# Moving the content remainder to VectorE, the value product ahead of the projection, and a set of DMAs to SyncE's queue, in a one-core attention and FFN layer

## The chip, the cores and the metric

The kernel runs on one core of a Trainium2 chip. A core has TensorE (PE) for matrix products, VectorE (DVE), ScalarE (ACT) and GpSimd (POOL) for work on elements, and SyncE (SP), which only issues DMAs. Every engine works through its own list of instructions in order; engines wait for each other by semaphores. The metric is the device time of one execution in microseconds.

## The reference, cut to what matters

```python
xn = layernorm(x)                                   # x: 8 x 256 x 512, fp32
c_q, c_kv = xn @ Wq_down, xn @ Wkv_down             # latent size 64
q_c, k_c, v_c = c_q @ Wq_up, c_kv @ Wk_up, c_kv @ Wv_up     # 128 heads of 4
q_r = (xn @ Wq_rope).reshape(b, s, 128, 64)         # 128 heads of 64
k_r = xn @ Wk_rope
scores = (q_c . k_c + q_r . k_r) / sqrt(68)
out = (softmax(scores) @ v_c).reshape(b, s, 512) @ Wo
g = silu(ffn(xn))                                   # 512 -> 1376 -> 512, with low-rank additions
return x + out * g
```

## The kernel before, in words

Most of the time goes to the attention. It runs over 16 groups of 8 heads, and in each group over 16 steps (`body(at, k)` for k = 0 to 15), each for two heads and two of the eight batch entries. The first and the last group are written out; the 14 between them are one hardware loop. fp32 precision comes from splitting an operand into a rounded part ("hi", fp32r, f16 or bf16) and the remainder ("lo").

What each engine does in body k, in its order:

- PE: the scores of step k-4 (`st`, 8 matmuls), the first row scores of step k-1 (`sx`, 4 matmuls, from which a maximum of each row is taken), and the projection of the queries of step k (12 matmuls of 512 columns, into the bank `pj` for even k and `ob` for odd k). The second row scores of step k-1 stand inside the projection. In every even body PE also runs `product(at, k-8)`: 32 short matmuls `ob<-pw,vb` that multiply the exponentials of two steps with the values, into `ob`. Since the projection of step k-1 lies in `ob` too, the product waits on `ql_done` until both query halves of step k-1 are out of it. In the kernel before, the product stands inside the projection, behind its first 3 matmuls (`if c == 1 ...`).
- ACT: the rounded queries of step k-1 (`slot<-ob` or `slot<-pj`), the exponentials of step k-4, their rounding; in bodies with k % 4 = 1 `content_hi`, which rounds a new block of key content; in bodies 13, 14, 15 and 0 a block of weights (`refill`).
- DVE: the query remainders of step k-1 (two `slot<-ob,slot` or `slot<-pj,slot`, counted by `ql_done`), then two reductions for row maxima (`mx<-sx`), with one remainder of exponentials (`pw<-pf,pw`) between them in even bodies.
- POOL: remainders of exponentials (three of four), the values' splitting (`planes` in bodies with k % 4 = 0, `kept_planes` with k % 4 = 3), the weights' remainder (`refill`), and in bodies with k % 4 = 2 `content_lo`: the remainder of the key content, one subtraction of 64 x 1024 elements.
- SP: DMAs that copy the content into the slots of step k (`load_content`), copy queries, store outputs, load values and weights.

In the last group, `tail` functions add loads and preparations for the FFN: `load_weights` issues its DMAs from ACT's queue, `sync_tail` from SP's. Three late stores of the first group (`LATE`) are issued by ACT. After the loop, `finish` runs the FFN and the output projection over four chunks.

Of the kernel before, what the change touches and what calls it, by code (L numbers as in the profile page):

```python
# [23 lines left out]
NBP = B // 2  # L24
# [605 lines left out]
def attention(nc, sb, sem, at_sems, passed, xh, xl, kc, krlh, c_in, probs, w_stage, wh, wl, wq_rope, w_staged, w_hi,  # L630
# [8 lines left out]
    with ctx:  # L639
# [129 lines left out]
        def sync(sp, head, tail):  # L769
# [35 lines left out]
            def body(at, k):  # L805
# [9 lines left out]
                if at.live(k - 1) and k <= STEPS:  # L815
                    copy_queries(at, k - 1)
                if at.last and k > STEPS:
                    if k < STEPS + 5:
                        store_o(at, 2 * k - 26)
                elif k % 2 and at.live(k - 9):  # L820
                    store_o(at, k - 9)
# [8 lines left out]
        def gpsimd(pool, head, tail):  # L830
# [4 lines left out]
            def body(at, k):  # L835
# [10 lines left out]
                if s == (3 if at.first and k < NS else 2) and k < STEPS and at.live(k - s + NS):  # L846
                    content_lo(at, k)
                if s == 0 and at.live(k - 4) and at.split(k - 4) and k - 4 < STEPS:
                    planes(at, k - 4)
# [16 lines left out]

            def content_lo(at, k):

                t = at.turn(k) + 1
                c = content[(k // NS + 1) % 2]  # L870
                hold(pool, passed, ct_hi, t + 1)
                if at.live(k - 5) and at.split(k - 5):
                    hold(pool, passed, lo_done[0][1], at.pairs(k - 5))
                if at.live(k - 4) and not at.split(k - 4):
                    hold(pool, passed, vx_ready, at.step(k) - 3)
                if k == 14:
                    hold(pool, passed, w_ready, NS * (at.g + 1) + 1)
                nc.gpsimd.tensor_tensor(c[:, 0:4:3, :], twice(c_in), c[:, 1:3, :], ALU.subtract).then_inc(ct_lo, 1)
                hold(pool, passed, ct_lo, t + 1)
# [63 lines left out]
        def scalar(act, head, tail):  # L943
# [4 lines left out]
            def body(at, k):  # L948
# [16 lines left out]
                if at.first:  # L965
                    for n in LATE.get(k, ()):
                        empty_tile(act, (NC - 1) * NE + n)
                    for n in LATE.get(k, ()):
                        store_tile(act, NC - 1, n)
# [77 lines left out]
        def vector(dve, head, tail):  # L1047
            def remainder(at, k):
# [12 lines left out]
            def body(at, k):  # L1061
                split = k % 2 == 0 and at.live(k - 5) and at.split(k - 5)
                if at.live(k - 1) and k <= STEPS:
# [18 lines left out]
        def tensor(pe, head, tail):  # L1082
# [85 lines left out]
            def project(at, k):  # L1168
# [9 lines left out]
                for c in range(KD):  # L1178
                    if c == 1 and k % 2 == 0 and at.live(k - 2 * NS):
                        product(at, k - 2 * NS)  # L1180
# [7 lines left out]
            def body(at, k):  # L1188
# [12 lines left out]
                if at.live(k - 1):  # L1201
                    row_scores(at, k - 1, 0)
                project(at, k)
# [26 lines left out]
def finish(nc, sb, at_sems, passed, sem, x_tok, xh, xl, lora, lora_raw, mk, ident, stored, s_dram, o_dram, r_dram, wo, w1qT, b1T, w3qT, b3T,  # L1230
# [165 lines left out]
    def load_weights(act, k):  # L1396
        if k in (2, 3, 6, 7):
# [4 lines left out]
            if k == 2:  # L1402
                act.wait_ge(b_zero, 1)
            act.dma_start(b13_rows[:, :, 0:FB], src.rearrange("p (i h f) -> p i h f", i=2, h=2)[:, :, half, :]
                         .unsqueeze(0).broadcast_to([LR // RANK, RANK, 2, FB])).then_inc(b_loaded, 16)
            for j in (0, 2) if half == 0 else (1,):
                lo = 3 * FB + 256 + 32 * j
                act.dma_start(b13_rows[:, j // 2, 352:352 + PIECE[j]], src[:, lo:lo + PIECE[j]]
                             .unsqueeze(0).broadcast_to([LR // RANK, RANK, PIECE[j]])).then_inc(b_loaded, 16)
        if k == 7:  # L1410
            act.wait_ge(ab2_zero, 1)
            for r in range(NR):
                act.dma_start(a2[0:FR[r], r, :, 0:RANK],
                             a2T.rearrange("(j p) n -> p j n", j=4)[128 * r:128 * r + FR[r], :, :]).then_inc(a2_loaded, 16)
        if k == 11:
            for r in range(NR):
                act.dma_start(w2_raw[r][0:FR[r]],
                             blocks(w2qT[128 * r:128 * r + FR[r], :])).then_inc(w2_loaded, 16)
        if k in (11, 13):
            act.wait_ge(ab2_zero, 2)  # L1420
            for j in range(2):
                row = 32 * (j + k - 11)
                act.dma_start(b2_raw[row:row + 3 * RANK], blocks(b2T).unsqueeze(0).broadcast_to([3, RANK, 4, 128])).then_inc(b2_loaded, 16)

    def sync_tail(sp, k):
# [9 lines left out]
        if k == 13:  # L1435
            sp.wait_ge(at_sems.proj_done, projected(11))
            sp.dma_start(wo_raw, wo.rearrange("(k p) n -> p k n", p=128)).then_inc(wo_loaded, 16)
        if k == 5:
            tiles_stored(sp, stored, range(NC * NE))
            for done in at_sems.lo_done[0] + at_sems.lo_done[1]:  # L1440
                sp.wait_ge(done, (NS * (NT - NBP) - SPLIT_FROM) // 2)
        if k in (5, 6, 8, 9):
            c = (5, 6, 8, 9).index(k)
            cs = slice(c * CH, (c + 1) * CH)
            sp.dma_start(s_raw[:, cs], s_dram[:, cs]).then_inc(s_loaded[c], 16)
        if k == 13:
# [3 lines left out]
            load_den(sp, 0)  # L1450
        if k == 16:
# [10 lines left out]
        if k == 17:  # L1462
            sp.wait_ge(recip, 1)
            store_recip(sp, 0)
# [120 lines left out]
    def act_tail(act, k, waiting=False):  # L1585
# [13 lines left out]
        load_weights(act, k)  # L1599
# [398 lines left out]
```

## Time and profile before

| what | us |
|---|---|
| median of 3 runs (lowest, highest) | 1931.89 (1930.65, 1934.33) |
| the profiled execution's own time | 1931.89 |
| its span, first to last instruction | 1929.8 |
| PE busy | 1862.6 (97%) |
| ACT, POOL, DVE busy | 1420.5, 1431.1, 1352.7 |
| mean granted TensorE clock, share of full speed | 0.992 |

The span is the time from the first to the last instruction of the profiled execution. Busy is the time in which an engine executes; matmuls overlap their neighbours, so a busy PE can still hold short gaps. In the loop's stretch, matmuls of 512 columns start every 0.23 us.

### The profile page before, as it was taken

To read this page: it belongs to the slowest core of one execution; us is meant where nothing else is said; L and a number is where in the kernel's file an instruction comes from. 1 tells how busy PE (TensorE), PEld (TensorE's weight loads), DVE (VectorE), ACT (ScalarE), POOL (GpSimd) and SP (SyncE) were. 2 spreads that over 40 slices of the span, in tenths; PEclk is the share of its full clock that TensorE was granted. 3 is DMA by queue.
4 is the path that set the end of the run, shared out by engine and by line. 5 is a ranking of instruction groups with operands and counts; after the bars stand their busy time and mean duration, and the time that the engine had idled before them with its cause. 6 is when DMAs were issued, how large, how long until landed. Compare 5 with 4: busy or idle time off the path is not lost.

```text
span 1929.8 us, 41469 instructions
## 1 busy us (share of the span) xinstructions
PE 1862.6 (97%) x12538; PEld 1474.3 (76%) x12538; DVE 1352.7 (70%) x1447; ACT 1420.5 (74%) x1948; POOL 1431.1 (74%) x1405
## 2 busy tenths in 40 slices
PE   8899999999999999999999999999999999888999
PEld 7677778878787877787878787887878787665666
DVE  8567667777777777777677777776777777567655
ACT  5558887888888888888888888888888887553222
POOL 5317888888888898889888988888888987105452
PEclk9999999999999999999999999999999999999999
DMA  8744444444444454545454444444454544655541
GB/s 250 234 85 111 102 108 103 104 106 105 110 105 110 96 116 97 115 96 116 97 117 98 107 106 108 104 105 108 101 113 101 114 97 107 147 138 168 159 146 57
DMA packets 186535, 225.23 MB, mean 117 GB/s; under 512 B 59710, under 2 KB 113758, under 8 KB 186462
## 3 DMA queue, kind: packets, MB, share of 16 engines
q1 hardware_dynamic: 178480, 221.30, 48.8%
q10 hardware_dynamic: 8006, 3.30, 0.7%
q8 instruction: 27, 0.44, 0.1%
q14 instruction: 22, 0.18, 0.0%
HBM read 61.26 MB, written 35.65 MB: 50 GB/s over the span
## 4 chain that ended last, share of the span: by engine, by line
PE 67%; SPq 15%; DMA 6%; DVE 5%; issue 5%; ACT 1%; DVEq 0%; ACTq 0%
PE st L1150 18%; PE pj L1184 14%; PE ob L1184 14%; PE sx L1163 10%; PE ob L1116 5%; SPq L755 3%; SPq L751 3%; DMA slot<-kx 3%; DMA slot<-kc 3%; SPq L798 2%; SPq L749 2%; SPq L128 1%; PE ap L1890 1%; SPq L773 1%; PE zp L1939 1%
## 5 line engine op out<-in xcount | busy, mean ns | idle before, releaser
L1058 DVE TENSOR_REDUCE mx<-sx 128x4 fp32r<-128x1024 f32 x512 | 626.9, 1224 | 362.6 <-PE sx L1163 359.9
L860 POOL TENSOR_TENSOR pw<-pf,pw 128x1024 f16<-128x1024 f32 x348 | 748.0, 2163 | 156.1 <-ACT pw L1038 128.4
L1029 ACT ACTIVATE pf<-st 128x1024 f32<-128x1024 f32 x464 | 445.8, 1010 | 2.8
L1150 PE MATMUL st<-slot,k 128*128 128x512 f32 x1024 | 408.7, 399 | 2.6 <-issue 2.6
L1150 PE MATMUL st<-slot,krlh 128*128 128x512 f32 x1024 | 402.2, 393 | 0.0
L1163 PEld LDWEIGHTS sx<-k,slot 88*128 88x128 f32 x2048 | 312.0, 190 | 106.9 <-DMA slot<-kc 30.4
L1163 PE MATMUL sx<-k,slot 88*128 88x256 f32 x2048 | 335.5, 286 | 41.2 <-DMA slot<-kc 29.4
L1038 ACT ACTIVATE pw<-pf 128x1024 f16<-128x1024 f32 x348 | 354.7, 1052 | 11.7
L1067 DVE TENSOR_TENSOR slot<-pj,slot 64x512 fp32r<-64x512 f32 x256 | 176.5, 689 | 108.0 <-ACT slot L960 102.8
L960 ACT ACTIVATE slot<-ob 64x512 fp32r<-64x512 f32 x256 | 151.8, 593 | 127.9 <-PE ob L1184 124.5
L1150 PEld LDWEIGHTS st<-slot,k 128*128 128x128 f32 x1024 | 192.6, 188 | 56.0 <-issue 3.4
L1150 PEld LDWEIGHTS st<-slot,krlh 128*128 128x128 f32 x1024 | 193.2, 189 | 37.4
L1184 PE MATMUL pj<-xh,wh 128*128 128x512 f32 x512 | 215.3, 421 | 0.0
L1184 PE MATMUL ob<-xl,wh 128*128 128x512 f32 x512 | 204.6, 400 | 0.0
L1184 PE MATMUL ob<-xh,wh 128*128 128x512 f32 x512 | 204.4, 399 | 0.0
L1184 PE MATMUL ob<-xh,wl 128*128 128x512 f32 x512 | 202.7, 396 | 0.0
L1184 PE MATMUL pj<-xl,wh 128*128 128x512 f32 x512 | 202.5, 396 | 0.0
L1184 PE MATMUL pj<-xh,wl 128*128 128x512 f32 x512 | 200.5, 392 | 0.0
L1067 DVE TENSOR_TENSOR slot<-ob,slot 64x512 fp32r<-64x512 f32 x256 | 176.5, 689 | 17.8 <-ACT slot L960 3.1
L1051 DVE TENSOR_TENSOR pw<-pf,pw 128x1024 f16<-128x1024 f32 x116 | 186.3, 1606 | 0.0
L960 ACT ACTIVATE slot<-pj 64x512 fp32r<-64x512 f32 x256 | 151.5, 592 | 47.1 <-PE pj L1184 43.8
L1009 ACT ACTIVATE o_sb<-ob 128x256 f32<-128x256 f32 x128 | 49.3, 385 | 102.4 <-PE ob L1116 102.4
(244 smaller groups left out, 2643.4 us busy)
## 6 DMA issues: line engine op xcount, KB each, us to landing
slot<-slot SPq DMA_DIRECT2D x256, 256.0 KB, 3.0
k<-kc SPq DMA_DIRECT2D x256, 128.0 KB
w_stage<-in_Wq_rope SPq DMA_DIRECT2D x64, 256.0 KB, 4.4
o_scratch<-o_sb SPq DMA_DIRECT2D x256, 64.0 KB
c_scratch<-stage SPq DMA_DIRECT2D x32, 256.0 KB, 2.9
c_in<-c_scratch SPq DMA_DIRECT2D x128, 64.0 KB, 2.8
k<-kc SPq DMA_DIRECT2D x128, 48.0 KB
k<-kx SPq DMA_DIRECT2D x128, 48.0 KB
```

The source lines that it names most:

```text
L751: sp.dma_start(k1[64:KC, s, :, :].bitcast(F32), c[32 + 8 * s:40 + 8 * s, 0:3, :].bitcast(F32)).then_inc(ct_in[s], 16)
L860: nc.gpsimd.tensor_tensor(pw[:, s, kt, 1], pf[:, 2 * odd + kt], pw[:, s, kt, 0], ALU.subtract).then_inc(lo_done[kt][odd], 1)
L960: nc.scalar.activation(slot1[0:64, (k - 1) % NS, e, :, :], bank(k - 1)[64 * e:64 * e + 64, :].rearrange("p (a n) -> p a n", a=2), ACT.Copy ...
L1029: nc.scalar.activation(dst, st[:, kt], ACT.Exp, scale=SCALE).then_inc(exp_done, 1)
L1038: nc.scalar.activation(pw[:, k % NS, kt, 0], pf[:, 2 * odd + kt], ACT.Copy).then_inc(hi_done[kt][odd], 1)
L1051: nc.vector.tensor_tensor(pw[:, k % NS, 1, 1], pf[:, 3], pw[:, k % NS, 1, 0], ALU.subtract).then_inc(lo_done[1][1], 1)
L1058: nc.vector.tensor_reduce(mx[:, p, lo:lo + 4], sx[:, :, :].rearrange("p a (b k) -> p (a b) k", b=2), axis=AX.X, op=ALU.max).then_inc(red_d ...
L1067: nc.vector.tensor_tensor(slot2[64:128, s, e, :, :], bank(k - 1)[64 * e:64 * e + 64, :].rearrange("p (a n) -> p a n", a=2), slot1[0:64, s, ...
L1116: last = nc.tensor.matmul(ob[j:j + m, s // 2, :], v_part, p, start=(s % 2 == 0 and kt == 0 and not part), stop=(s % 2 == 1 and kt == 1 and ...
L1150: last = nc.tensor.matmul(st[:, kt, h, :].rearrange("p (e n) -> p e n", e=PH), kk, q[:, s, :, h, :], start=(n == 0), stop=(n == 1))
L1163: last = nc.tensor.matmul(sx[:, h, qt * S:(qt + 1) * S], slot1[0:KC, s, half, h, qt * 128:qt * 128 + 128], k1[0:KC, s, h, :], start=True, ...
L1184: last = nc.tensor.matmul(bank(k), w[:, s, c, :], xx[:, c, ts], start=(c == 0 and n == 0), stop=(c == KD - 1 and n == 2))
```

## The change

It does five things.

1. `content_lo` moves from POOL to DVE. It stands at the head of DVE's body (k % 4 = 2; k = 3 for the first one), ahead of the query remainders.
2. `planes` moves on POOL from bodies with k % 4 = 0 to the place where `content_lo` was, two bodies later.
3. `product(at, k-8)` moves on PE from behind the first 3 matmuls of the projection to ahead of it, directly behind the first row scores.
4. The stores of the first group's late tiles move from ACT's queue to SP's.
5. In the last group all DMAs of `load_weights` move from ACT's queue to SP's; the load of `s_raw` now stands ahead of the loads of `w1`; the load of the first denominators moves from body 13 to 11, their reciprocal on DVE from body 16 to inside body 12 (behind the query remainders, ahead of the row maxima), and its store from body 17 to 14.

```diff
 sync body:
+                if at.first:
+                    for n in LATE.get(k, ()):
+                        store_tile(sp, NC - 1, n)
 gpsimd body:
-                if s == (3 if at.first and k < NS else 2) and k < STEPS and at.live(k - s + NS):
-                    content_lo(at, k)
-                if s == 0 and at.live(k - 4) and at.split(k - 4) and k - 4 < STEPS:
-                    planes(at, k - 4)
+                if s == 2 and at.live(k - 6) and at.split(k - 6):
+                    planes(at, k - 6)
-            def content_lo(at, k):
...
-                nc.gpsimd.tensor_tensor(c[:, 0:4:3, :], twice(c_in), c[:, 1:3, :], ALU.subtract).then_inc(ct_lo, 1)
 scalar body:
-                    for n in LATE.get(k, ()):
-                        store_tile(act, NC - 1, n)
 vector:
+            def content_lo(parity, t):
+                c = content[parity % 2]
+                dve.wait_ge(ct_hi, t + 1)
+                nc.vector.tensor_tensor(c[:, 0:4:3, :], twice(c_in), c[:, 1:3, :], ALU.subtract).then_inc(ct_lo, 1)
 vector body:
                 split = k % 2 == 0 and at.live(k - 5) and at.split(k - 5)
+                if k % NS == (3 if at.first and k < NS else 2) and k < STEPS and at.live(k - k % NS + NS):
+                    content_lo(k // NS + 1, at.turn(k) + 1)
                 if at.live(k - 1) and k <= STEPS:
 tensor, project and body:
                 for c in range(KD):
-                    if c == 1 and k % 2 == 0 and at.live(k - 2 * NS):
-                        product(at, k - 2 * NS)
...
                     row_scores(at, k - 1, 0)
+                if k % 2 == 0 and at.live(k - 2 * NS):
+                    product(at, k - 2 * NS)
                 project(at, k)
 the tails of the last group:
-    def load_weights(act, k):
...
+    def sync_tail(sp, k):
+        if k == 5:
+            tiles_stored(sp, stored, range(NC * NE))
...
+        if k in (5, 6, 8, 9):
...
+            sp.dma_start(s_raw[:, cs], s_dram[:, cs]).then_inc(s_loaded[c], 16)
         if k in (2, 3, 6, 7):
...
-            act.dma_start(b13_rows[:, :, 0:FB], src.rearrange("p (i h f) -> p i h f", i=2, h=2)[:, :, half, :]
+            sp.dma_start(b13_rows[:, :, 0:FB], src.rearrange("p (i h f) -> p i h f", i=2, h=2)[:, :, half, :]
...
-        if k == 13:
+        if k == 11:
             sp.wait_ge(at_sems.ct_lo, NT)
             for q in range(2):
                 sp.wait_ge(at_sems.o_stored[q], 32 * (NT - 3))
             load_den(sp, 0)
+        if k == 14:
+            sp.wait_ge(recip, 1)
+            store_recip(sp, 0)
...
-        load_weights(act, k)
...
+            if k == 12:
+                dve.wait_ge(den_loaded, 16)
+                nc.vector.reciprocal(den1[0][:, :], den1[0][:, :]).then_inc(recip, 1)
             if k == 16:
                 weight_o_lo(dve, 0)
             return
-        if k == 16:
-            dve.wait_ge(den_loaded, 16)
-            nc.vector.reciprocal(den1[0][:, :], den1[0][:, :]).then_inc(recip, 1)
```

How the instructions stand on PE in body 2 of the loop, from the first row scores (`sx`) on, before:

```order
L1163 MATMUL sx<-k,slot 128x256 [waits ct_in1,qh_done]
L1163 MATMUL sx<-k,slot 128x256 x3
L1172 REGISTER_ALU
L1184 MATMUL pj<-xh,wh 128x512 [waits w_ready]
L1184 MATMUL pj<-xl,wh 128x512
L1184 MATMUL pj<-xh,wl 128x512
L1091 REGISTER_ALU [waits vx_ready,exp_done]
L1099 REGISTER_ALU [waits lo_done10,lo_done11,lo_done01,lo_done00]
L1116 MATMUL ob<-pw,vb 26x256 [waits ql_done]
L1116 MATMUL ob<-pw,vb 26x256 x31
```

and at the same place in the changed kernel:

```order
L1155 MATMUL sx<-k,slot 128x256 [waits ct_in1,qh_done]
L1155 MATMUL sx<-k,slot 128x256 x3
L1083 REGISTER_ALU [waits vx_ready,exp_done]
L1091 REGISTER_ALU [waits lo_done10,lo_done11,lo_done01,lo_done00]
L1108 MATMUL ob<-pw,vb 26x256 [waits ql_done]
L1108 MATMUL ob<-pw,vb 26x256 x31
L1164 REGISTER_ALU
L1174 MATMUL pj<-xh,wh 128x512 [waits w_ready]
```

The product (`ob<-pw,vb`), with its wait on `ql_done`, now stands 3 projection matmuls earlier.

On DVE, from the two row maxima of body 1 into body 2 of the loop, before:

```order
L1058 TENSOR_REDUCE mx<-sx 128x4 [waits smax_done]
L1056 REGISTER_ALU
L1058 TENSOR_REDUCE mx<-sx 128x4 [waits smax_done]
L1066 ISA
L1067 TENSOR_TENSOR slot<-ob,slot 64x512 [waits qh_done] x2
```

and now:

```order
L1048 TENSOR_REDUCE mx<-sx 128x4 [waits smax_done]
L1046 REGISTER_ALU
L1048 TENSOR_REDUCE mx<-sx 128x4 [waits smax_done]
L1035 ISA
L1036 TENSOR_TENSOR kx<-c_in,kx 64x2x512 [waits ct_hi]
L1058 ISA
L1059 TENSOR_TENSOR slot<-ob,slot 64x512 [waits qh_done] x2
```

The content remainder (`kx<-c_in,kx`) has come between the row maxima and the two query remainders that `ql_done` counts.

On DVE in body 12 of the last group, the changed kernel has this (`sl` is a remainder of the FFN's input; before, the same rows stood there without the reciprocal):

```order
L1059 TENSOR_TENSOR slot<-ob,slot 64x512 [waits qh_done] x2
L1678 TENSOR_TENSOR sl<-s_raw,sh 128x512 [waits sh_done] x2
L1681 RECIPROCAL den_0<-den_0 128x512 [waits den_loaded]
L1048 TENSOR_REDUCE mx<-sx 128x4 [waits smax_done] x2
L1059 TENSOR_TENSOR slot<-pj,slot 64x512 [waits qh_done] x2
```

The reciprocal, and its wait for the load of the denominators, now stands ahead of the row maxima.

## Rows read from the trace of the kernel before

**Rows 1.** Busy time by stretch, the loop and a piece of the last group.
```profile
core 0: us, PE busy (x) PEld busy (x) DVE busy (x) ACT busy (x) POOL busy (x), PEclk, DMA share, GB/s
178.00:1640.00 1462.00, 1436.64 (x10175) 1153.36 (x10174) 1048.52 (x1031) 1205.79 (x1602) 1260.34 (x1203) 1.00 0.48 106
1684.00:1693.00 9.00, 7.38 (x30) 6.14 (x31) 3.67 (x5) 2.30 (x4) 0.00 (x0) 0.81 0.65 157
```

**Rows 2.** Waits of PE: for whom, us in total, times, longest.
```profile
PE ob L1116 <- DVE slot L1067: 0.7, 1, 0.7
```

**Rows 3.** Timeline of PE, body 10 of a middle group: start, duration, instruction.
```profile
955.42 0.40 PE L1184 MATMUL pj<-xh,wh 128*128 128x512 f32 x1
...
956.21 1.05 PE L1116 MATMUL ob<-pw,vb 128*26 128x256 f16 x32
...
957.53 0.40 PE L1184 MATMUL pj<-xl,wh 128*128 128x512 f32 x1
```

**Rows 4.** Timeline of DVE, the same place.
```profile
952.62 1.22 DVE L1058 TENSOR_REDUCE mx<-sx 128x4 fp32r<-128x1024 f32 x1 [1.33 <-PE sx L1163]
953.94 1.41 DVE L1067 TENSOR_TENSOR slot<-ob,slot 64x512 fp32r<-64x512 f32 x2
```

**Rows 5.** Timeline of POOL, the same place.
```profile
951.89 2.15 POOL L860 TENSOR_TENSOR pw<-pf,pw 128x1024 f16<-128x1024 f32 x1 [0.18 <-POOL pw L857]
954.22 2.39 POOL L878 TENSOR_TENSOR kx<-c_in,kx 64x1024 fp32r<-64x1024 f32 x1 [0.18 <-POOL pw L860]
958.96 2.15 POOL L860 TENSOR_TENSOR pw<-pf,pw 128x1024 f16<-128x1024 f32 x1 [2.35 <-ACT pw L1038]
```

**Rows 6.** Groups by line on DVE: count, busy us, mean ns, idle before.
```profile
L1051 DVE TENSOR_TENSOR pw<-pf,pw 128x1024 f16<-128x1024 f32 x116 | 186.3, 1606 | 0.0
L555 DVE TENSOR_TENSOR kc<-c_in,kc 64x1024 fp32r<-64x1024 f32 x1 | 1.2, 1222 | 0.2 <-ACT kc L458 0.2
```

**Rows 7.** Timeline, last group, body 10, where DVE has an extra instruction.
```profile
1673.91 0.95 DVE L1707 TENSOR_TENSOR xl<-x_raw,xh 128x768 fp32r<-128x768 f32 x1
1674.89 1.41 DVE L1067 TENSOR_TENSOR slot<-ob,slot 64x512 fp32r<-64x512 f32 x2
...
1676.44 1.93 PE L1116 MATMUL ob<-probs,va 128*26 128x256 f32 x32
```

**Rows 8.** Timeline, POOL and DVE both in subtractions, body 2.
```profile
905.94 2.37 POOL L878 TENSOR_TENSOR kx<-c_in,kx 64x1024 fp32r<-64x1024 f32 x1 [0.18 <-POOL pw L860]
...
906.64 2.76 DVE L1051 TENSOR_TENSOR pw<-pf,pw 128x1024 f16<-128x1024 f32 x1
```

**Rows 9.** Timeline of DVE, ACT, POOL and PE, from body 13 into body 14.
```profile
977.75 1.22 DVE L1058 TENSOR_REDUCE mx<-sx 128x4 fp32r<-128x1024 f32 x1 [1.32 <-PE sx L1163]
...
978.05 0.63 ACT L1043 ACTIVATE wh<-w_stage 128x512 fp32r<-128x512 f32 x1
...
978.86 1.29 POOL L923 TENSOR_TENSOR wl<-w_stage,wh 128x512 fp32r<-128x512 f32 x1
...
980.55 0.40 PE L1184 MATMUL pj<-xh,wh 128*128 128x512 f32 x1
```

**Rows 10.** Timeline of DVE and PE, body 12.
```profile
966.37 1.41 DVE L1067 TENSOR_TENSOR slot<-ob,slot 64x512 fp32r<-64x512 f32 x2
...
967.85 0.40 PE L1184 MATMUL pj<-xh,wh 128*128 128x512 f32 x1
```

**Rows 11.** Timeline, first group: late stores on ACT's queue, PE's wait for content.
```profile
83.06 0.83 ACTq L321 DMA_DIRECT2D v_scratch<-stage  x2
...
91.06 0.71 PE L1163 MATMUL sx<-k,slot 88*128 88x256 f32 x4 [3.70 <-DMA slot<-kc]
```

**Rows 12.** Timeline, last group: the wait for `s_raw`, PE behind it, the reciprocal.
```profile
1652.81 0.63 ACT L1603 ACTIVATE sh<-s_raw 128x512 fp32r<-128x512 f32 x1 [4.82 <-DMA s_raw<-s_scratch]
...
1654.63 0.71 PE L1163 MATMUL sx<-k,slot 88*128 88x256 f32 x4 [3.75 <-ACT slot L960]
...
1731.81 3.34 DVE L1694 RECIPROCAL den<-den 128x512 f32<-128x512 f32 x1
```

**Rows 13.** Timeline of PE: two waits for content, one in the loop, one in the last group.
```profile
899.17 0.74 PE L1163 MATMUL sx<-k,slot 88*128 88x256 f32 x4 [1.45 <-DMA slot<-kc]
...
1685.62 0.71 PE L1163 MATMUL sx<-k,slot 88*128 88x256 f32 x4 [2.52 <-DMA slot<-kc]
```

More of the change, by code:

```diff
@@ L865, in body @@
                     refill(at.g, 3)
-            def content_lo(at, k):
[L869 to L877, printed above, removed]
-                nc.gpsimd.tensor_tensor(c[:, 0:4:3, :], twice(c_in), c[:, 1:3, :], ALU.subtract).then_inc(ct_lo, 1)
-                hold(pool, passed, ct_lo, t + 1)
             def whole(at, k):
@@ L1394, in load_num_part @@
                      .rearrange("g e q r n -> (g e q) r n")).then_inc(loaded, 16)
-    def load_weights(act, k):
+    def sync_tail(sp, k):
+        if k == 5:
+            tiles_stored(sp, stored, range(NC * NE))
+            for done in at_sems.lo_done[0] + at_sems.lo_done[1]:
+                sp.wait_ge(done, (NS * (NT - NBP) - SPLIT_FROM) // 2)
+        if k in (5, 6, 8, 9):
+            c = (5, 6, 8, 9).index(k)
+            cs = slice(c * CH, (c + 1) * CH)
+            sp.dma_start(s_raw[:, cs], s_dram[:, cs]).then_inc(s_loaded[c], 16)
         if k in (2, 3, 6, 7):
@@ L1402, in load_weights @@
             if k == 2:
-                act.wait_ge(b_zero, 1)
-            act.dma_start(b13_rows[:, :, 0:FB], src.rearrange("p (i h f) -> p i h f", i=2, h=2)[:, :, half, :]
+                sp.wait_ge(b_zero, 1)
+            sp.dma_start(b13_rows[:, :, 0:FB], src.rearrange("p (i h f) -> p i h f", i=2, h=2)[:, :, half, :]
                          .unsqueeze(0).broadcast_to([LR // RANK, RANK, 2, FB])).then_inc(b_loaded, 16)
@@ L1407, in load_weights @@
                 lo = 3 * FB + 256 + 32 * j
-                act.dma_start(b13_rows[:, j // 2, 352:352 + PIECE[j]], src[:, lo:lo + PIECE[j]]
+                sp.dma_start(b13_rows[:, j // 2, 352:352 + PIECE[j]], src[:, lo:lo + PIECE[j]]
                              .unsqueeze(0).broadcast_to([LR // RANK, RANK, PIECE[j]])).then_inc(b_loaded, 16)
[L1410 to L1425, printed above, removed]
         if k in (5, 9):
@@ L1434, in sync_tail @@
             sp.dma_start(raw[:, 2, 352:352 + PIECE[2]], src[:, 3 * FB + 320:4 * FB]).then_inc(w13_loaded[w], 16)
-        if k == 13:
[L1436 to L1446, printed above, removed]
+        if k == 11:
             sp.wait_ge(at_sems.ct_lo, NT)
@@ L1450, in sync_tail @@
             load_den(sp, 0)
+        if k == 14:
+            sp.wait_ge(recip, 1)
+            store_recip(sp, 0)
+        if k == 13:
+            sp.wait_ge(at_sems.proj_done, projected(11))
+            sp.dma_start(wo_raw, wo.rearrange("(k p) n -> p k n", p=128)).then_inc(wo_loaded, 16)
+        if k == 7:
+            sp.wait_ge(ab2_zero, 1)
+            for r in range(NR):
+                sp.dma_start(a2[0:FR[r], r, :, 0:RANK],
+                             a2T.rearrange("(j p) n -> p j n", j=4)[128 * r:128 * r + FR[r], :, :]).then_inc(a2_loaded, 16)
+        if k == 10:
+            for r in range(NR):
+                sp.dma_start(w2_raw[r][0:FR[r]],
+                             blocks(w2qT[128 * r:128 * r + FR[r], :])).then_inc(w2_loaded, 16)
+        if k in (11, 13):
+            sp.wait_ge(ab2_zero, 2)
+            for j in range(2):
+                row = 32 * (j + k - 11)
+                sp.dma_start(b2_raw[row:row + 3 * RANK], blocks(b2T).unsqueeze(0).broadcast_to([3, RANK, 4, 128])).then_inc(b2_loaded, 16)
         if k == 16:
@@ L1462, in sync_tail @@
         if k == 17:
-            sp.wait_ge(recip, 1)
-            store_recip(sp, 0)
             sp.wait_ge(at_sems.mrow_in[1], 16 * NT)
```

## The prediction, written before the changed kernel was run

> **What bounds the kernel now.** I read the busy times by stretch first. In the loop (178 to 1640 us) PE is busy for 1436.6 of 1462 us at full clock, POOL for 1260, ACT for 1206, DVE for 1049 [rows 1]. So PE sets the pace, and about 25 us of idle time is all that any other engine could give back there. The waits of PE come next: on DVE's query remainders its product waited once in the whole run, for 0.7 us [rows 2]. The reader should take from this that a change can help only by removing PE work, and this one removes none: it reorders it. The question is whether it makes PE wait, so I then read the timelines of the engines around one product.
>
> In body 10 of a middle group the first row scores are over where the projection starts, at 955.42. Its three matmuls take 0.69 us (0.23 each), and the product starts at 956.21, 0.10 later than a gapless PE would [rows 3]. DVE reduces from 952.62 to 953.84, and its two query remainders run from 953.94 to 955.35 [rows 4]. The product needs the second one, and it has 0.86 us in hand. The change spends this reserve twice: it takes the three matmuls away from in front of the product, and puts an instruction in front of the remainders.
>
> **The cost of the content remainder on DVE.** The same operation, 64 x 1024 fp32, has run once on DVE: 1.22 us; on POOL it takes 2.39 [rows 5, 6]. In body 10 of the last group DVE has an extra subtraction just there. It starts at 1673.91, the remainders follow 0.03 behind its end and finish at 1676.30, and the product starts at 1676.44, 0.14 behind them [rows 7]. I use these distances, and start the extra instruction 0.08 before the reduction's end, since DVE's neighbours overlap by that much.
>
> Body with k % 4 = 2: reduction ends 953.84, content remainder 953.76 to 954.98, query remainders 955.01 to 956.42, product at 956.56. Without any wait it would start at 955.42 + 0.10 = 955.52. PE loses 1.04 us, and nothing behind it is shortened, because the same matmuls follow. How often: products start with body 8 of the first group, and the content of the last turn is not made in the last group, so there are 2 + 14 x 4 + 3 = 61 such bodies with a product. 15 of them are bodies 14 (below), 46 are not: 46 x 1.04 = 47.8 us.
>
> **Blocking by POOL.** Where a POOL subtraction was running (905.94 to 908.31), DVE's subtraction of SBUF operands took 2.76 us instead of about 1.2: it ended 1.09 after POOL did [rows 8]. Over all 116 of them the mean is 1606 ns, some 0.38 above the 1.22 of the unblocked one [rows 6]. The new instruction is of this kind, so it can be blocked. In body 10 POOL ends its `pw` at 954.04 [rows 5], and since the product and the exponentials' rounding behind it move forward by the 0.7 us of three matmuls, I expect it to end before 953.76; then POOL starts on the short instructions of `planes`. Bounds 0 and 0.38 for each; I take 0.1, nearer to zero, because POOL's conflicting instructions are short there: 46 x 0.1 = 4.6 us.
>
> Body 14 is different. ACT's weight block ends at 978.68, and POOL's `wl` starts behind it, at 978.86, for 1.29 us; DVE is free at 978.97 - 0.08 = 978.89 [rows 9]. If POOL is first, by 0.03 to 0.2 us, DVE ends at about 980.15 + 1.09 = 981.24, the remainders at 982.68, and the product starts at 982.82 where it could start at 980.65: 2.17 us. If DVE is first, it is 1.1. I take 2.0: 15 x 2.0 = 30 us.
>
> **The product's move alone.** In bodies with k % 4 = 0 the remainders end at 967.78 and the row scores at 967.85 [rows 10]. With the 0.14, the product starts at 967.92, no later than the 967.95 of a gapless order. The waits ahead of it now stand behind short matmuls and could cost up to 0.2 us more, 62 times; the content wait that often follows one body later would take up part of it. Bounds 0 and 12 us, I take 0. `planes` leaves bodies 0 and takes the place of `content_lo` in bodies 2, where POOL had idled 2.35 us for ACT [rows 5]; it costs nothing, and if that cover were gone, its 2.5 us would delay `pw`, which has two bodies of reserve.
>
> The GPSIMD Engine Reference of the Trainium skill ("Engine selection") sends a two-input elementwise operation to VectorE, at about half the time. By it alone the move would save 61 x (2.39 - 1.22) = 71 us; it would be right if POOL's time were on the path, and rows 1 and 5 say that it is not.
>
> **First group.** The late stores took 0.83 us a pair on ACT's queue. On SP's they stand ahead of the content copies for which PE already waits 3.70 us [rows 11]. Bounds 0 and 3 us; I take 1.
>
> **Last group.** ACT waited 4.82 us for `s_raw`, and PE 3.75 us for ACT [rows 12]. `s_raw` now goes out ahead of three larger loads, so this wait should shrink or go, and with it what a slower clock cost behind it (at most the 1.7 us of rival C): -5 us. Against it stand 3.34 us of reciprocal ahead of a reduction that PE's second row scores need [rows 12], and some 15 more DMAs on SP, where each can push a content copy back: +5 us together. Bounds -6 and +8, I take 0.
>
> **Sum**, on the profiled execution's own 1931.9 (1929.8 of span and 2.1 around it, equal to the median of the runs): 47.8 + 4.6 + 30 + 0 + 1 + 0 = 83.4, so 2015 us.
>
> **The rivals.**
>
> A. POOL's load was pacing the loop (the other side). POOL is busy 86% of the loop, more than ACT, and loses 2.39 us in every fourth body. If its lateness were behind PE's waits for content, the change would give back up to the 25 us of PE idle, and about 5 in the last group: 1931.9 - 15 = 1917 at half of it. It decides if DVE's extra instruction is hidden, which needs at least 1.04 us of reserve in front of the product. Against it: the 2.35 us of POOL idle behind the very instruction, and that PE's idle stands in front of DMAs. Chance 0.05.
>
> B. Blocking is usual, not rare. If the new instruction meets POOL as often as `pw` on DVE does, it costs 0.38 instead of 0.1: 46 x 0.28 = 13 more, 2028 us. For it: `planes` starts on POOL at just the time when DVE wants the port. Chance 0.20.
>
> C. The clock. Behind a wait of 2.52 us in the last group the granted clock was 0.81 of full over 9 us, which is about 1.7 us lost; behind a wait of 1.45 us in the loop it stayed at 1.00 [rows 1, 13]. The new wait of body 14, about 2 us, lies between. If it acts like the longer one, 15 x 1.7 = 26 more: 2041 us. The shorter ones should do nothing. Chance 0.12.
>
> D. DVE gets in ahead of POOL in body 14: 15 x (2.0 - 1.1) = 13.5 less, 2002 us. Chance 0.16.
>
> E. Nothing of note: PE's product does not depend on `ql_done` as I read it, or the wait is hidden. 1932 us, or 1927 with the last group's gain. Chance 0.02.
>
> **How the numbers follow.** My own case has 0.45. It, B, C and D make 0.93, all slower. Their ends, with the last group's -6 to +8 and the unhidden 12 us of waits, give 1988 to 2048 for 8 in 10. What a measurement can tell from no change is about 0.2%, 4 us. Faster 0.05, same 0.02, slower 0.93.
>
> **What the changed profile would show.** PE's waits should have a line of the product for DVE's `slot` with 46 entries of near 1 us and 15 near 2, where there was one. DVE should show 63 more instructions `kx<-c_in` and `kc<-c_in` of 1.2 us, longer where POOL runs; POOL's busy time falls by 63 x 2.39 = 150 us and its waits grow by more. In bodies with k % 4 = 0 the product should follow the row scores within 0.1 to 0.2 us. Each group of the loop should grow by 3 x 1.14 + 2.0 = 5.4 us. If PE's waits for DVE add up to under 20 us, my reading of the order on DVE is wrong. If the loop has grown by over 110 us, look at the granted clock and at DVE's mean duration of the new instruction.

## The result and the profile after

| | before | after |
|---|---|---|
| median of 3 runs (lowest, highest), us | 1931.89 (1930.65, 1934.33) | 2035.25 (2030.65, 2039.58) |
| the profiled execution's own time, us | 1931.89 | 2042.96 |
| its span, us | 1929.8 | 2041.1 |
| mean granted TensorE clock | 0.992 | 0.981 |

The change makes the kernel slower by 103 us: a ratio of 1.0532, 95% interval 1.0492 to 1.0573. The forecast was 2015 us, with a range of 1988 to 2048. The profiled execution of the changed kernel lies 7.7 us above its median, so what is read from its trace adds up to 111 us, not 103.

The waits of PE, first rows (engine, line and operation, what it waited for: us in total, times, longest). They answer to [rows 2]:

```profile
PE ob L1108 <- DVE slot L1059: 81.8, 64, 2.2
PE sx L1155 <- DMA slot<-kc: 29.0, 18, 3.3
PE sx L1155 <- DVE mx L1048: 8.6, 3, 7.9
PE sx L1155 <- DMA slot<-kx: 6.7, 5, 2.3
```

The first row is the product's wait for the query remainders. Where there was one of 0.7 us, there are now 64 with 81.8. The busy times of the page: POOL lost 147 us (1431.1 to 1283.6), where 150 were forecast; DVE grew by 48 only, since its own 116 remainders of exponentials fell from a mean of 1606 ns to 1215, the time of an unblocked one (45 us less, worth nothing here). PE's busy time grew by 24.4 us (1862.6 to 1887.0) for the same 12538 matmuls, which is a first sign of a slower clock.

```profile
PE 1887.0 (92%) x12538; PEld 1506.3 (74%) x12538; DVE 1400.7 (69%) x1510; ACT 1422.0 (70%) x1948; POOL 1283.6 (63%) x1342
```

To see where the 111 us come in, I follow the same instructions through both traces: the product in body 0 of the loop's first group, the one in body 0 of the last group, and the last product. In the timeline (start, duration, engine, line, operation, idle before and its releaser) they are, before:

```profile
175.96 1.05 PE L1116 MATMUL ob<-pw,vb 128*26 128x256 f16 x32
1605.23 1.05 PE L1116 MATMUL ob<-pw,vb 128*26 128x256 f16 x32
1747.81 1.93 PE L1116 MATMUL ob<-probs,va 128*26 128x256 f32 x32 [1.16 <-ACT probs L1029]
```

and after:

```profile
177.30 1.05 PE L1108 MATMUL ob<-pw,vb 128*26 128x256 f16 x32
1703.88 1.05 PE L1108 MATMUL ob<-pw,vb 128*26 128x256 f16 x32
1855.60 3.42 PE L1108 MATMUL ob<-probs,va 128*26 128x256 f32 x32 [3.46 <-ACT probs L1014]
```

So the start grew by 1.3 us, the loop of 14 groups by 97.3 (1429.3 to 1526.6), the last group by 9.1 (142.6 to 151.7), and the rest by 3.5 (182.0 to 185.5).

Now one turn of the loop. Four products one after another in bodies with k % 4 = 2 start at 898.52 (body 10, wait 1.02), 925.74 (body 14), 955.09 (body 2 of the next group, 1.02) and 981.59 (body 6, 1.17). The one of body 14, with matmuls behind it:

```profile
925.74 1.06 PE L1108 MATMUL ob<-pw,vb 128*26 128x256 f16 x32 [1.97 <-DVE slot L1059]
926.73 0.72 PE L1174 MATMUL pj<-xh,wh 128*128 128x512 f32 x1
927.24 0.63 PE L1174 MATMUL pj<-xl,wh 128*128 128x512 f32 x1
927.67 0.63 PE L1174 MATMUL pj<-xh,wl 128*128 128x512 f32 x1
929.38 1.03 PE L1155 MATMUL sx<-k,slot 88*128 88x256 f32 x4
```

What released it, on DVE, and POOL beside it:

```profile
922.07 2.17 DVE L1036 TENSOR_TENSOR kc<-c_in,kc 64x1024 fp32r<-64x1024 f32 x1
924.28 1.41 DVE L1059 TENSOR_TENSOR slot<-ob,slot 64x512 fp32r<-64x512 f32 x2
921.88 1.29 POOL L910 TENSOR_TENSOR wl<-w_stage,wh 128x512 fp32r<-128x512 f32 x1 [0.28 <-ACT wh L1028]
```

The content remainder starts 0.19 us behind POOL's `wl` and takes 2.17 instead of 1.22 us; the product follows the remainders at once. This is the prediction's body 14 to a tenth: it had the remainder end 1.09 us behind POOL, and it is 1.07. What I had not put in the sum stands in the three `pj` rows: matmuls of 512 columns start every 0.43 us instead of 0.23. The view by stretches gives the granted clock, the third column from the right:

```profile
888.00:925.70 37.70, 34.70 (x226) 27.99 (x224) 27.42 (x27) 30.00 (x40) 28.83 (x28) 1.00 0.45 95
925.70:929.40 3.70, 3.66 (x39) 2.83 (x40) 2.36 (x2) 2.55 (x4) 1.70 (x3) 0.65 0.59 140
929.40:998.00 68.60, 64.71 (x455) 52.77 (x454) 47.37 (x48) 52.28 (x70) 49.06 (x52) 0.99 0.45 99
```

Behind its wait of 1.97 us PE ran the product at full clock still, then the projection matmuls and most of the row scores at 1.2 GHz (four `sx` matmuls in 1.03 us, where they take 0.64 to 0.75 otherwise), and then at 2.4 again. Thirteen of the loop's 14 groups have such a wait (1.94 to 2.15 us), and all 13 have the slow stretch behind it. In the first group of the loop the wait was 1.02 (product at 272.64), and there is none. From the product of body 14 to the next one are 13.98 us (925.74 to 939.72); in the first group, without the stretch, they are 12.43 (272.64 to 285.07), as from body 10 to 12 (1007.73 to 1020.15, 12.42). So a stretch costs 1.56 us. The Trainium skill, "TensorE: Matmul & The Clock Gate" (Part 1), says that the array has just the two levels of 1.2 and 2.4 GHz, chosen by how busy PE has been recently. These rows agree; which stalls are long enough is read here from the waits.

### The profile page after: what moved, and what is told of

Same layout as the page of the kernel before. It is cut to its first block, busy times and chain, and to the rows that moved or that the text cites. A ratio compares the mean times of both kernels' runs of the same rounds, so it can differ in the third digit from the quotient of the medians.

```text
span 2041.1 us, 41280 instructions
## 1 busy us (share of the span) xinstructions
PE 1887.0 (92%) x12538; PEld 1506.3 (74%) x12538; DVE 1400.7 (69%) x1510; ACT 1422.0 (70%) x1948; POOL 1283.6 (63%) x1342
## 4 chain that ended last, share of the span: by engine, by line
PE 53%; SPq 15%; DVE 10%; issue 10%; DMA 6%; ACT 1%; DVEq 0%; POOL 0%; ACTq 0%
PE pj L1174 14%; PE st L1142 11%; PE ob L1174 11%; PE sx L1155 8%; PE ob L1108 5%; DVE slot L1059 4%; SPq L755 3%; SPq L751 3%; DMA slot<-kx 3%; DMA slot<-kc 2%; SPq L798 2%; SPq L749 2%; SPq L128 1%; DVE kc L1036 1%; DVE kx L1036 1%
## 5 line engine op out<-in xcount | busy, mean ns | idle before, releaser
L1155 PEld LDWEIGHTS sx<-k,slot 88*128 88x128 f32 x2048 | 317.7, 194 | 112.0 <-DMA slot<-kc 30.7
L1155 PE MATMUL sx<-k,slot 88*128 88x256 f32 x2048 | 340.7, 289 | 46.2 <-DMA slot<-kc 29.0
L1174 PE MATMUL pj<-xh,wh 128*128 128x512 f32 x512 | 222.3, 434 | 0.0
L1174 PE MATMUL pj<-xl,wh 128*128 128x512 f32 x512 | 209.2, 409 | 0.0
L1174 PE MATMUL pj<-xh,wl 128*128 128x512 f32 x512 | 206.6, 404 | 0.0
L1108 PE MATMUL ob<-pw,vb 128*26 128x256 f16 x3712 | 123.0, 275 | 76.0 <-DVE slot L1059 76.0
L1108 PEld LDWEIGHTS ob<-pw,vb 128*26 128x26 bf16 x3712 | 85.2, 93 | 99.9 <-DVE slot L1059 85.2
```

What stands on the lines that cost most here:

```text
L1108: last = nc.tensor.matmul(ob[j:j + m, s // 2, :], v_part, p, start=(s % 2 == 0 and kt == 0 and not part), stop=(s % 2 == 1 and kt == 1 and ...
L1155: last = nc.tensor.matmul(sx[:, h, qt * S:(qt + 1) * S], slot1[0:KC, s, half, h, qt * 128:qt * 128 + 128], k1[0:KC, s, h, :], start=True, ...
L1174: last = nc.tensor.matmul(bank(k), w[:, s, c, :], xx[:, c, ts], start=(c == 0 and n == 0), stop=(c == KD - 1 and n == 2))
```

## The experiments

All times are medians beside runs of the kernel before on the same chip (1934 to 1936 us there); the ratio, with its 95% interval, is to these. The "loop" is the stretch between the two products named above, 1429.3 us before and 1526.6 after.

**1. The product's move alone.** On the kernel before:

```diff
 tensor, project:
-                    if c == 1 and k % 2 == 0 and at.live(k - 2 * NS):
-                        product(at, k - 2 * NS)
 tensor, body:
+                if k % 2 == 0 and at.live(k - 2 * NS):
+                    product(at, k - 2 * NS)
                 project(at, k)
```

> The kernel before with the product's move alone: the content remainder stays on POOL, the tails stay as they were. My theory, that only the extra instruction ahead of the query remainders makes the product wait: the remainders end at the row scores' end, so the product waits at most 0.1 us, no wait on DVE of over 0.3 us in the loop, a loop group of 102.0 us as before, 1932 us (up to 1944 if each of the 62 products in bodies with k % 4 = 0 loses 0.2). Rival, that the move spends a reserve and this by itself costs: with 0.69 us less ahead of it, the product of bodies with k % 4 = 2 waits some 0.7 us, about 43 us in all, 1975 us.

1933.7 us, 1.0003 [0.9987, 1.0018]; loop 1429.0. No product in the loop waits for DVE. The move by itself costs nothing.

**2. The remainder on DVE alone.** The content remainder and `planes` as in the change, the product behind three matmuls, the old tails.

> The kernel before with the content remainder on DVE (and the values' planes in its place on POOL), but the product still behind three matmuls of the projection, and the tails as before. The product then starts 1.27 us behind the row scores' start where nothing holds it; in the changed kernel it came 1.81 behind it in body 10 and about 2.75 in body 14. So my theory gives a wait of some 0.5 us in 46 bodies and 1.4 in 15: 44 us. For the clock there are two versions. If only a wait of about 2 us brings the slower clock, there is no half-speed stretch in each group and the time is 1976 us. If the slower clock comes with body 14's delay of whatever size, 13 x 1.5 = 20 more, 1996 us. Rival, that the three matmuls cover it all: 1932 us.

1972.85 us, 1.0209 [1.0182, 1.0236]; loop 1465.4, which is 36 more (forecast: 1976, or 1996 with slow stretches). A product of a body with k % 4 = 2 and one of a body 14:

```profile
873.60 1.05 PE L1107 MATMUL ob<-pw,vb 128*26 128x256 f16 x32 [0.32 <-DVE slot L1058]
900.11 1.06 PE L1107 MATMUL ob<-pw,vb 128*26 128x256 f16 x32 [1.35 <-DVE slot L1058]
901.43 0.40 PE L1175 MATMUL pj<-xl,wh 128*128 128x512 f32 x1
```

In the loop the waits are 0.32 to 0.58 us (one of 0.85) and in body 14 mostly 1.24 to 1.45, and behind these `pj` goes on at 2.4 GHz: the version without slow stretches holds. The one slow stretch of this loop stands behind a wait of 1.65 us for content. The two moves together cost more than their sum (1 and 40 us, against some 98 without the tails, experiment 3): the three matmuls had covered 0.7 us of each wait, and without them body 14's wait gets long enough for the slower clock.

**3. The remainder on DVE behind the second reduction.** The changed kernel with

```diff
 vector, body:
-                if k % NS == (3 if at.first and k < NS else 2) and ...:
-                    content_lo(k // NS + 1, at.turn(k) + 1)
                 if at.live(k - 1) and k <= STEPS:
...
                     maxima(at, k - 1, 1)
+                if k % NS == (3 if at.first and k < NS else 2) and ...:
+                    content_lo(k // NS + 1, at.turn(k) + 1)
```

> The changed kernel, with the content remainder on DVE behind the second reduction of its body instead of ahead of the query remainders. DVE idles 0.78 us there before the next remainders, and 1.3 us between the two reductions of the next body, so its 1.2 us fit. My theory (the place on DVE costs, not the engine): no product waits over 0.3 us, no half-speed stretch in the loop, a loop group of 102.0 us, and of the 111 us only the last group's and the FFN's part stays, about 4 to 8: 1938 us. Rival, that VectorE is the wrong engine for it wherever it stands (its reductions delay PE's second row scores): some 0.6 us in 61 bodies, 1970 us. Second rival, that the product's move costs by itself: over 1950 us, with waits of the product on DVE.

1938.14 us, 1.0026 [1.0004, 1.0047]; loop 1428.4, as before the change, with no wait of a product for DVE and no slow stretch in it. In this kernel, where PE waits 1.2 to 1.6 us for content once in each group anyway, the place on DVE costs and not the engine: some 98 of the 103 us hang on one instruction standing in front of the query remainders.

**4 and 5. Who is first in body 14.** The first attempt made POOL wait ahead of the wrong one of its four `wl` instructions (s == 1, which comes 6 us later); the second holds the right one:

```diff
 gpsimd, refill:
                 hold(pool, passed, w_hi, g * NS + s + 1)
+                if s == 0:
+                    hold(pool, passed, ct_lo, g * NS + 1)
```

> The changed kernel, with one wait added on POOL: the weights' remainder of body 14 waits until the content remainder on DVE is done, so DVE is first there. My theory: DVE's instruction takes 1.22 us there instead of 2.17, the product waits 1.1 us as in the other bodies, 15 x 1.0 = 15 us less; and the half-speed stretch behind it is gone in every group, another 13 x 1.5 = 20 us. Together 35 us below the changed kernel, 2000 us. Rival, that the slower clock has another cause (three waits of 1.1 us in a group, the work in bodies 13 to 0): the stretches stay and the time is 2020 us. Second rival, that POOL is only pushed back and delays something else: the weights' remainder comes 1.3 us later, with 6 us of reserve before the projection that needs it; if it hasn't, PE waits on it in body 1.

> The changed kernel with POOL held back at the right place: the first of the next group's four weights' remainders, which ran beside the content remainder of body 14, now waits until that one is done (the run before this one held back the second, which comes 6 us later, and changed nothing). Theory, that this neighbour lengthens DVE's instruction and that only a wait of the product of about 2 us is followed by the slower clock: the content remainder takes 1.2 to 1.4 us in body 14, the product waits 1.1, no half-speed stretch behind it in any group, 15 x 1.0 + 13 x 1.5 = 35 us less, 2000 us. Rival, that the clock falls there for something else than the length of this wait: the stretches stay, 2020 us. Second rival, that DVE's 2.17 us has another cause than POOL: nothing changes, 2037 us.

The first: 2037.21 us, 1.0545 [1.0515, 1.0576], the changed kernel again, since its edit didn't touch the neighbour. It still tells something: of the product's 13 waits of 1.96 us or more in the loop 11 were followed by a slow stretch and two were not (491.00, a wait of 2.03, and 1688.94).

The second: 2010.56 us, 1.0386 [1.0356, 1.0417], some 27 to 31 less than the changed kernel; loop 1491.4, 35 less. The waits and one body 14:

```profile
PE ob L1110 <- DVE slot L1061: 68.3, 64, 2.0
909.37 1.22 DVE L1038 TENSOR_TENSOR kc<-c_in,kc 64x1024 fp32r<-64x1024 f32 x1
910.77 1.27 POOL L912 TENSOR_TENSOR wl<-w_stage,wh 128x512 fp32r<-128x512 f32 x1 [1.85 <-DVE kc L1038]
912.08 1.05 PE L1110 MATMUL ob<-pw,vb 128*26 128x256 f16 x32 [1.01 <-DVE slot L1061]
913.40 0.40 PE L1176 MATMUL pj<-xl,wh 128*128 128x512 f32 x1
```

DVE's instruction takes 1.22 us, the wait is 1.01, and no group of the loop has a slow stretch. The waits fell by 13.5 us (81.8 to 68.3), and 13 stretches of 1.56 make the other 20 of the loop's 35. POOL as the neighbour and the clock behind the long wait are both shown. The Trainium skill's "Perfetto Trace Analysis" ("Optimizing Scalar/DVE Operations") warns that GpSimd and DVE share an SBUF read port, so that moving work between the two might not help. The 2.17 us beside POOL against 1.22 with POOL held back agree with it; that it is this port, no run here shows by itself, and with POOL held back over two thirds of the change's loss stay.

**6 and 7. The last group's part alone.** The kernel before with the new tails, and the same with the reciprocal and its store back in bodies 16 and 17:

```diff
 in the last group's vector tail, of 6 (7 undoes it):
+            if k == 12:
+                dve.wait_ge(den_loaded, 16)
+                nc.vector.reciprocal(den1[0][:, :], den1[0][:, :]).then_inc(recip, 1)
```

> The kernel before with only the last group's part of the change: the load_weights DMAs on SyncE's queue, s_raw ahead of w1, the denominators' load in body 11, the reciprocal inside body 12, its store in body 14. In the changed kernel the difference of the two traces fell by 5.6 us where the wait for s_raw had been and grew by 10.8 at the reciprocal, of which 4.0 came back later, and the FFN began 1.5 and went on 2 us slower. So I expect +3 us (0 to 8): 1937. Rival, that the last group's loss came from the product's waits there and the tails are neutral: 1934. Other rival, that s_raw's gain of 5 is whole and the reciprocal's wait is hidden when DVE has no content remainder: 1929.

> The kernel with only the last group's part of the change, but the reciprocal on DVE back in body 16 and its store in body 17. Theory: the 7.5 us that PE waits for a reduction behind the reciprocal (which itself waits for its load) are what the tails cost; PE's wait for DVE's reduction is under 1 us, and the time falls from 1.0042 of the kernel before to at or under 1.000, 1930 to 1935. Rival: the content copies that are pushed back by the 15 more DMAs on SyncE cost as much, and PE waits at the same place for a copy of the content: 1940.

1942.14 us, 1.0042 [1.0004, 1.008], and 1937.6, 1.0017 [1.0000, 1.0035]. The longest wait of each in the last group:

```profile
1705.98 1.23 PE L1163 MATMUL sx<-k,slot 88*128 88x256 f32 x4 [7.54 <-DVE mx L1058]
```

```profile
1705.20 1.20 PE L1163 MATMUL sx<-k,slot 88*128 88x256 f32 x4 [4.51 <-DMA slot<-kx]
```

At the same place PE waits for the reduction behind the reciprocal in the one and for a content copy in the other. The last groups take 144.4 and 141.2 us (142.6 before). In these two traces the reciprocal costs about 3 us and the copies take over the rest of its wait, but the intervals overlap (1 to 15 us slower, and 0 to 7). Experiment 3, which has the whole tails too, is slower by 1 to 9 us. So the tails cost a few us, and which part of them is not settled.

**8. `s_raw` first alone.** The kernel before with its four loads ahead of those of `w1`.

> The kernel before with only s_raw's loads ahead of those of w1 on SyncE. In the prediction this was worth 5 us: ScalarE's wait for s_raw (4.82) goes, PE's wait of 3.75 behind it too, and the slower clock with it: 1930. Rival, from the combined version, where a content copy was 4.1 us late at about this place: SyncE's queue is full there, the four loads only change places with the content copies behind them, and the wait changes its name: 1934, with a DMA wait on slot of 3 to 4 us where the wait for ScalarE was.

1934.21 us, 1.0000 [0.9983, 1.0018], as the rival had it. The wait of 3.75 us on ScalarE [rows 12] is gone, and this stands about where it was:

```profile
1656.61 0.71 PE L1163 MATMUL sx<-k,slot 88*128 88x256 f32 x4 [3.15 <-DMA slot<-kx]
```

SyncE issues there without a pause, from `s_raw` at 1646.58 over `w1` to the content copies at 1649.56 to 1652.33. The copies still stand behind all of these loads, and the wait changes its name.

**9. Content copies first.** The traces so far all had a wait of 1.2 to 1.7 us for a content copy once in each group (they are most of the 29.0 us in 18 of the waits' second row). SyncE's instructions ahead of it, in the kernel before:

```profile
892.69 0.41 SPq L782 DMA_DIRECT2D v_it<-v_scratch  x1
893.32 0.85 SPq L128 DMA_DIRECT2D c_in<-c_scratch  x2
894.37 0.53 SPq L749 DMA_DIRECT2D k<-kc  x1
894.95 0.81 SPq L751 DMA_DIRECT2D k<-kc  x1
895.81 1.36 SPq L755 DMA_DIRECT2D slot<-kc  x2
```

```diff
 sync, body, on the kernel before:
                     if k % NS == 0:
                         if k or not at.first:
                             content_split(sp, at, k)
-                        load_v(at, k)
-                        if at.live(k + NS):
-                            next_content(at, k)
                     if k > 1 or not at.first:
                         load_content(sp, at, k)
+                    if k % NS == 0:
+                        load_v(at, k)
+                        if at.live(k + NS):
+                            next_content(at, k)
```

> The kernel before with one reordering on SyncE in bodies with k % 4 = 0: the copies of the content into the slots stand ahead of the loads of the values and of the next content. In the trace of before PE waits 1.45 to 1.63 us for such a copy once in each of 14 groups, in body 1; SyncE issues values and next content from 892.69 to 894.2 and the copies behind them from 894.37 to 897.2. Theory, that the queue's order sets this wait: the copies go out 1.7 us earlier, the waits go, 14 x 1.5 = 21 us less: 1913. Rival, that the copies wait for something else (the stage of the weights ahead of them, the landing): 1934, the waits stay. Other rival, that the next content now comes too late for ScalarE's rounding in body 1, some 1.5 us a block: above 1934.

1899.57 us, 0.9823 [0.9805, 0.9841]: 1.8% faster than the kernel before, clear of the noise, and below the 1913 us that I expected. The waits for content, 35 us in 23 before, are down to 11.4 in 5, and only one of 0.2 us of them is in the loop:

```profile
PE sx L1164 <- DMA slot<-kc: 7.9, 4, 4.2
PE sx L1164 <- DMA slot<-kx: 3.5, 1, 3.5
```

The loop takes 1400.1 us, 29 less, where the waits account for 22 and one slow stretch for 1.6; the other 5 are spread over the groups, and I have no row for them.

**10, 11 and 12. VectorE on top of that.** All three have the copies first and the content remainder on DVE. In 10 it stands behind the second reduction, the product behind three matmuls, `s_raw` first; in 11 it stands between the two reductions of the next body, the product ahead; 12 is 10 with the product ahead and `s_raw` as before.

> A version meant to beat both: the kernel before with (a) the content copies ahead of the other loads on SyncE, (b) the content remainder on DVE behind the second reduction, the product left behind three matmuls, (c) s_raw ahead of w1 on SyncE, and nothing else of the change. (a) -21, (b) 0 (the run with the remainder behind the reduction had a clean loop), (c) -5: 1908 us. Rival, that (b) costs something by delaying DVE's reductions once the content waits no longer absorb it: 0.3 x 61 = 18 us more, 1926. It differs from the run with (a) alone by (b) and (c); if (a) alone is as fast, (b) and (c) are worth nothing.

> The kernel with the content copies first on SyncE (1900 us), and with the change's two parts on top in another form: the product ahead of the projection, and the content remainder on DVE between the two reductions of the next body (k % 4 = 3), where DVE idled 1.3 us. Theory: its 1.22 us fit in, no wait of the product and none for the reductions over 0.3 us; but PE sets the pace, so freeing POOL gives nothing: 1900 us, the same as without. Rival: where POOL blocks it, it takes up to 2.2 us, the second reduction is late and PE waits 0.5 us in 60 bodies, 1925 us, as in the combined version. Other rival: it comes too late for the content copies at the start of the next body, and the waits for content return, 1920 us.

> The combined version without s_raw's move and with the product ahead of the projection: content copies first on SyncE, content remainder on DVE behind the second reduction, product ahead. It tells why this place on DVE cost nothing in one kernel (1.0026) and 25 us in the other. Theory: the place of the product decides. With it ahead, POOL's pair of remainders starts 0.7 us earlier against DVE's reductions, its first half is over sooner, the content remainder takes some 1.55 us instead of 2.2 and the reduction behind it comes in time: no wait for a reduction in the loop, 1900 us. Rival: the order of SyncE's queue decides, because the waits for content had hidden it: 60 waits of 0.4 us for a reduction as in the combined version, 1930 us.

1936.5 us, 0.9999 [0.9988, 1.0010]; 1919.03, 0.9916 [0.9890, 0.9943]; 1909.53, 0.9874 [0.9841, 0.9907]. The theories had 1908, 1900 and 1900, and all are slower than 9. In 10 the blocking is back at another place: the waits, and DVE's content remainder of bodies 2 and 10 (count, busy, mean ns):

```profile
PE sx L1155 <- DVE mx L1048: 25.2, 60, 0.9
L1036 DVE TENSOR_TENSOR kx<-c_in,kx 64x1024 fp32r<-64x1024 f32 x32 | 70.8, 2211 | 1.0
```

and in 12:

```profile
PE sx L1155 <- DVE mx L1048: 3.4, 8, 0.7
L1036 DVE TENSOR_TENSOR kx<-c_in,kx 64x1024 fp32r<-64x1024 f32 x32 | 55.1, 1723 | 1.0
```

With the product ahead the instruction takes 1723 ns instead of 2211 and 25 us of waits go to 3.4: the product's place decides, as expected (12 also lacks the move of `s_raw`, worth nothing by experiment 8). In 10 POOL's pair of remainders starts 0.98 us ahead of DVE's instruction (960.98 and 961.96), which takes 2.26; in 12 it starts 1.66 ahead (947.68 and 949.34), and it takes 1.57. But 12 is still 10 us behind 9, of which its waits in the loop explain 3.6; the rest is open. In 11 the reductions are not late but the query remainders behind them are (the product waits 41 times, 17.9 us). So the theory that these places on DVE are free once PE is gapless is wrong: each of the three versions cost some 10 us or more.

## Why the prediction held, and the step that was mis-sized

The sum said 83.4 us; the median moved 103, the profiled execution 111. By its steps:

- **k % 4 = 2, 1.04 us each, and the blocking there:** the waits are 1.02 to 1.30. Of the loop's 56 waits of the product (81.8 us less 2.1 in the first and 6.0 in the last group: 73.7), 13 are the long ones (some 26.6), so the other 43 have a mean of 1.10. I had 1.14 with 0.1 of blocking. The instruction has a mean of 1.25 us in bodies 2 and 10 (`kx`, beside 1.22 unblocked) and takes mostly 1.36 to 1.51 in body 6, which is less than the 0.38 of rival B, so B is out.
- **Body 14, 2.0 us:** 1.94 to 2.15, but 13 of them instead of 15. In the first group DVE was first by 0.13 us, took 1.22, and POOL's `wl` took 2.24, which is rival D. In the loop's first group POOL was early instead: `wl` ran from 268.71 to 270.00 and DVE's instruction started at 269.92. Both waits were about 1.
- **The product's move, 0:** experiment 1 says 0. In bodies with k % 4 = 0 the product starts 0.57 us behind the start of the row scores there, and the same in the changed kernel.
- **The clock, left out of the sum:** this is the term that was mis-sized. The sum had 0 for it, and rival C had 26 us with a chance of 0.12. The clock cost 13 x 1.56 = 20 us, less the one stretch of the loop before. C was right, on top of my own case. That 83.4 and 20 make 2035, the measured median, is partly luck: the traces differ by 111 us, and the terms below are in that. The error was in reading [rows 13]. I had one wait of 1.45 us with a clock of 1.00 behind it and one of 2.52 with 0.81, and a new wait of about 2 between them, and gave C only 0.12. Nothing in those rows says that. With an expected wait midway between a harmless and a harmful one the chance is nearer a half, and 10 to 13 us belong in the sum. The trace of before had a nearer row too: the 1.00 of [rows 1] is rounded over 1462 us, and inside it, in the loop, this wait of 1.63 us is followed by matmuls at half the clock:

```profile
286.12 0.74 PE L1163 MATMUL sx<-k,slot 88*128 88x256 f32 x4 [1.63 <-DMA slot<-kc]
287.05 0.63 PE L1184 MATMUL ob<-xl,wh 128*128 128x512 f32 x1
287.47 0.63 PE L1184 MATMUL ob<-xh,wl 128*128 128x512 f32 x1
```

  The 12 waits of 1.45 to 1.57 us in that loop have no such stretch; the longest wait has one, and the new wait was expected to be longer still. The prediction's own sign, to look at the clock if the loop grew by over 110 us, did not go off: the loop grew by 97.3, with each group at 7.0 instead of 5.4.
- **Restarts:** 97.3 - 73.7 - 19 leaves some 5 us in the loop, and most of it stands at the 56 waits. Without a wait the product starts 0.57 us behind the start of the row scores; with a wait of 1.02 it is 1.65, and with 1.17 it is 1.81, so each delay is some 0.07 us longer than the wait. I had not reckoned with it.
- **First group, +1 and two product waits:** the trace has 1.3 us until the loop's first product: 1.1 and 0.95 of product waits against 0.4 less in the wait for content (3.30 instead of 3.70). The +1 for the late stores did not come.
- **Last group, 0 (-6 to +8):** 9.1 us, of which 3.4 (three product waits) were forecast in the terms above. The -5 for `s_raw` was wrong in its reason: I followed ScalarE's wait and forgot what is queued behind the loads that move up (experiment 8). The reciprocal was worse than 3.34 us, since it also stood waiting for its own load:

```profile
1802.07 3.35 DVE L1681 RECIPROCAL den<-den 128x512 f32<-128x512 f32 x1 [5.59 <-DMA den<-o_scratch]
1806.74 1.22 PE L1155 MATMUL sx<-k,slot 88*128 88x256 f32 x4 [7.91 <-DVE mx L1048]
```

  DVE's list stood still for 8.9 us, with a reduction behind it that PE needed. Without the rest of the change these tails cost a few us (experiments 6 and 7).
- **The FFN's +3.5:** 182.0 to 185.5. Over the 12 experiments, which leave the FFN as it is, the stretch takes 178.5 to 185.4 us, so I don't put it down to the change.
- **Rivals A and E:** POOL lost 147 us of work and nothing came back: with POOL relieved and no product held up, experiment 3's loop takes 1428.4 us where it took 1429.3. So A is out; E is out with the first row of the waits. D is what experiment 5 made happen in every group.

## What to carry to other kernels

Moving work from a slower to a faster engine is worth nothing while neither is what the pacing engine waits for, and costs its length less the reserve that is left, if it stands in front of an instruction which that engine waits for; here another place on the same engine took some 98 us of the loss away. Two moves that each look free can spend the same reserve, so price them together. Look for waits that are already there: the largest gain in this kernel, 1.8%, came from four copies that went ahead of the loads in front of them, at the one wait which the trace of before shows in each group.

## What the runs showed of the hardware

- The slower clock follows the longer waits of PE in an otherwise gapless stream. Of 26 waits of the product of 1.94 to 2.15 us in the loops of two kernels 24 were followed by a stretch at 1.2 GHz, and none of its waits of 1.0 to 1.45 us. Waits of 1.45 to 1.65 us for content were followed by one in 1 of the loop's groups in the kernel before and in 3 of them in experiment 6, where waits of 1.55 and 1.60 were followed by one and waits of 1.63 and 1.64 were not. So no single length divides them. A stretch costs 1.56 us here, nearly as much as the wait that it follows.
- A fp32 subtraction of SBUF operands on DVE took 1.22 us alone and 2.17 beside one POOL subtraction of 1.29 us; with POOL held back it was 1.22 again (experiment 5). Where the product stands, and with it when POOL's subtractions start, changed the mean of 32 such instructions from 2211 to 1723 ns (10 and 12).
